# Cross-attention and a routed FFN: routing of a batch spread over four steps, scatters three-three-two, row copies as transfers

**Profiler page.** How to read it: one execution, slowest core, us unless ns; L and a number is a source line. 1 busy time by engine, 2 the same in 40 slices (tenths; PEclk the granted TensorE clock), 3 DMA queues, 4 the chain that set the end, 5 groups by cost and what they waited for, 6 DMA issues and landing times. The chain is left out here.

```text
span 780.8 us, 14883 instructions
## 1 busy us (share of the span) xinstructions
PE 664.9 (85%) x3963; PEld 517.8 (66%) x3964; DVE 473.0 (61%) x1602; ACT 386.3 (49%) x1451; POOL 409.6 (52%) x435
## 2 busy tenths in 40 slices
PE   4899888889889888889851399999999999999575
PEld 3467656656656556666530298888888888899364
DVE  0666877777777778777756155555555555555174
ACT  1366655665656565556530155555555555555000
POOL 1221455655556655556655356666666676667200
PEclk9999999999999999999995599999999999999798
DMA  9999622212222122222146655556666566542598
GB/s 286 225 198 172 175 81 94 91 65 88 81 81 101 64 91 77 84 88 94 55 136 197 182 147 165 164 166 163 165 166 169 148 165 170 156 105 63 219 423 326
DMA packets 67382, 114.91 MB, mean 147 GB/s; under 512 B 13699, under 2 KB 53083, under 8 KB 64992
## 3 DMA queue, kind: packets, MB, share of 16 engines
q1 hardware_dynamic: 52000, 80.90, 39.0%
q0 software_dynamic: 15360, 33.74, 11.7%
HBM read 70.20 MB, written 52.76 MB: 157 GB/s over the span
## 5 line engine op out<-in xcount | busy, mean ns | idle before, releaser
L514 POOL DMA_INDIRECT parts<-scratch,idt x192 | 188.1, 980 | 102.0 <-issue 82.7
L461 POOL DMA_INDIRECT rows<-wdn,slots x120 | 117.8, 981 | 42.4 <-issue 33.4
L848 DVE TENSOR_SCALAR idt<-xt,skip 128x1 int32<-128x1 f32 x192 | 41.1, 214 | 139.2 <-ACT act_ L605 138.9
L482 POOL TENSOR_TENSOR wdn<-wdn 128x256 f32<-128x256 f32 x64 | 47.0, 734 | 136.6 <-DVE wdn L701 136.0
L577 ACT ACTIVATE wdn<-pS,wdn 128x128 f32<-128x128 f32 x256 | 90.3, 374 | 0.0
L1052 PE MATMUL pE<-wgu,xtT 128*128 x384 | 79.5, 330 | 0.0
L1052 PE MATMUL pS<-wgu,xtT 128*128 x384 | 78.5, 327 | 0.0
L942 PEld LDWEIGHTS pS<-wdn 128*128 128x128 f32 x512 | 68.1, 194 | 14.7 <-issue 11.2
L927 PE MATMUL pQ<-wdn 96*128 96x512 f32 x128 | 73.7, 658 | 0.4 <-ACT wdn L570 0.4
L942 PE MATMUL pS<-wdn 128*128 128x128 f32 x512 | 68.2, 277 | 0.0
L997 PE MATMUL pY<-wdn 128*128 128x256 f32 x256 | 66.8, 383 | 0.3 <-ACT wdn L548 0.3
(11 more groups left out here) (190 smaller groups left out, 1411.9 us busy)
## 6 DMA issues: line engine op xcount, KB each, us to landing
xt<-rows SPq DMA_DIRECT2D x192, 129.0 KB, 2.4
wgu<-in_w_gu SPq DMA_DIRECT2D x16, 768.0 KB, 4.0
wgu<-parts SPq DMA_DIRECT2D x12, 1024.0 KB, 16.6
rows<-xt SPq DMA_DIRECT2D x8, 1032.0 KB, 14.6
wdn<-parts SPq DMA_DIRECT2D x4, 1024.0 KB, 29.3
parts<-scratch,idt POOLq DMA_INDIRECT x192
wdn<-in_w_down SPq DMA_DIRECT2D x7, 384.0 KB, 5.1
wdn<-in_ctx SPq DMA_DIRECT2D x16, 128.0 KB, 2.1
```

The costliest lines, as they stand in the source:

```text
L461: nc.gpsimd.indirect_dma_start(rows.ap(), bass.IndirectOffsetOnAxis(ap=slots[:, a, k:k + 1], axis=0), outrow[a][:, k, :], None).then_inc(S ...
L482: nc.gpsimd.tensor_tensor(qs[:, gg % 2, :, LAT:P], ropet[:, 0], ropet[:, 1], ALU.add).then_inc(S["rope_set"][gg], 1)
L514: nc.gpsimd.indirect_dma_start(parts.ap(), bass.IndirectOffsetOnAxis(ap=idt[:, t % XB:t % XB + 1], axis=0), yt[:, p, :], None, bounds_chec ...
L848: V.tensor_scalar(idt[:, t % XB:t % XB + 1], xt[:, t % XB, IDC:IDC + 1], skipr[:, bass.ds(n * UNROLL + t, 1)], None, ALU.add)
```

**Starting point.**

- median of three runs: 778.46 us
- the profiled execution: 782.9 us, span 780.8 us
- TensorE busy, whole span: 664.9 us (85%)
- 100 to 390 us (attention, steady): TensorE 254.21, VectorE 214.35, ScalarE 174.59, GpSimd 165.82 us busy of 290
- 390 to 420 us (last routing): TensorE 12.32 us busy of 30
- 475 to 740 us (experts): TensorE 253.89 us busy of 265

**Task.**

```python
x = x + xattn(layernorm(x), ctx, seg, ...)   # 16 heads; keys k with seg-8 <= k <= seg
x = x + ffn(layernorm(x), ...)               # 64 experts, 8 chosen per token

# xattn (q = layernorm(x), kv = ctx)
kv_c = kv @ W_kvc;  q_c = q @ W_dq
scores = (q_nope . k_nope + rope(q_rope) . rope(k_rope)) * scale
scores = where((k_ids <= seg) & (k_ids >= seg - 8), scores, -1e30)
out = (softmax(scores) @ v) @ W_o
# ffn
probs = softmax(x @ W_router)
top_w, top_idx = top_k(probs, 8);  top_w = top_w / sum(top_w)
hmid = silu(x @ W_gate[e]) * (x @ W_up[e]) * weight[e]
out = sum over the chosen e of hmid @ W_down[e]
```

**Modification.** The masks of all 16 batches are made once at the start and multiplied by a scaled identity. ScalarE normalises x and copies the key's latent part, VectorE did both before. The eight copies of a row are made by a transfer on SyncE's queue, not by GpSimd. VectorE's routing block is cut into `find_slots` (step 2), `pick` (step 3) and `fill_rows` (step 0 of the next batch). GpSimd issues the scatters three, three and two in steps 0, 1 and 2, where it issued four and four in steps 0 and 1.

```diff
+            def copy_rows(b, d):
+                a = own(b, d)
+                sp.wait_ge(S["xrow_set"], after(b, d))
+                if a:
+                    sp.wait_ge(S["prefilled"], 9 * 16)
+                else:
+                    need(sp, S["sent"], at(b, d) * (TOPK * 16))
+                sp.dma_start(outrow[a][:, :, 0:D], xrow[:, :].unsqueeze(1).to_broadcast([P, TOPK, D])).then_inc(S["xcopy_set"], 16)
...
+                if g == 3 and live(b, -2) and not own(b, -2):
+                    copy_rows(b, -2)
+                if isinstance(b, int) and b == NB + 1 and g == 0:
+                    copy_rows(b, -2)
...
-                nc.gpsimd.tensor_copy(outrow[a][:, :, 0:D], xrow[:, :].unsqueeze(1).to_broadcast([P, TOPK, D])
-                                      ).then_inc(S["xcopy_set"], 1)
...
+                if live(b, -3) and not own(b, -3):
+                    if isinstance(b, int) and b >= NB:
+                        choices = {0: range(4), 1: range(4, TOPK)}.get(g)
+                    else:
+                        choices = {0: range(3), 1: range(3, 6), 2: range(6, TOPK)}.get(g)
+                    if choices and not (isinstance(b, int) and b > NB):
+                        send(b, -3, choices)
...
-                if g < 2 and live(b, -3):
-                    if isinstance(b, int) and b == NB + 1:
-                        if g == 0:
-                            send(b, -3, range(EARLY, TOPK))
-                    else:
-                        send(b, -3, range(g * TOPK // 2, (g + 1) * TOPK // 2))
...
-            for g in range(2):
-                step(NB + 2, g)
+            for b in range(NB + 1, NB + 3):
+                send(b, -3, range(TOPK))
...
+            def norm(b):
+                nc.scalar.activation(xn, xall[:, bass.ds(b, 1), :].rearrange("p b d -> p (b d)"), ACT.Identity,
+                                     bias=shift[:, bass.ds(b, 1)], scale=rstd[:, bass.ds(b, 1)]).then_inc(S["xn_set"], 1)
...
+                if g == 2 and live(b, 0):
+                    need(act, S["z_mm"][NG - 1], at(b, 0))
+                    nc.scalar.activation(kval, ktok[:, 0:LAT], ACT.Copy).then_inc(S["kval_set"], 1)
...
+            V.tensor_tensor(apart, const("kidx").unsqueeze(1).to_broadcast([P, NB, P]),
+                            segmid[:, :].unsqueeze(2).to_broadcast([P, NB, P]), ALU.subtract).then_inc(S["mask_set"], 1)
+            dve.wait_ge(S["mask_set"], 1)
+            V.tensor_tensor(apart, apart, apart, ALU.mult).then_inc(S["mask_set"], 1)
+            dve.wait_ge(S["mask_set"], 2)
+            V.tensor_scalar(mask, apart, (0.5 * LOOKBACK + 0.5) ** 2, None, ALU.is_gt).then_inc(S["mask_set"], 1)
...
-            def send_rows(b):
+            def find_slots(b):
...
                 V.max(slot8[:, :], placem).then_inc(S["slot8_set"], 1)
+
+            def pick(b):
...
                 V.tensor_tensor(picked[:, :, :], picked[:, :, :], prob.unsqueeze(1).to_broadcast([P, TOPK, NE]),
                                 ALU.mult).then_inc(S["picked_set"], 1)
+
+            def fill_rows(b, d):
+
+                a = own(b, d)
                 dve.wait_ge(S["picked_set"], after(b, d))
                 V.reduce_sum(w8[:, :], picked[:, :, :], AX.X).then_inc(S["w8_set"], 1)
+                if a == 0:
+                    need(dve, S["sent"], at(b, d) * (TOPK * 16))
...
-                dve.wait_ge(S["xcopy_set"], after(b, d))
+                dve.wait_ge(S["xcopy_set"], after(b, d) * 16)
...
+                if g == 0 and live(b, -3) and not (isinstance(b, int) and b > NB):
+                    fill_rows(b, -3)
...
-                    send_rows(b)
+                    find_slots(b)
...
+                if g == 3 and live(b, -2):
+                    pick(b)
+                    if own(b, -2):
+                        fill_rows(b, -2)
...
-                    T.matmul(pS[:, :], identb[:, :], bias[:, :].unsqueeze(1).to_broadcast([P, GH, P]), start=True, stop=True)
+                    T.matmul(pS[:, :], identb[:, :], mask[:, bass.ds(at(b, d), 1), :].to_broadcast([P, GH, P]), start=True, stop=True)
```

More of the change, by code:

```diff
@@ L121, in build @@
         wkr = early[0:LAT, 12800:12800 + ROT]
+        apart = early[:, 13312:13312 + NB * P].rearrange("p (b c) -> p b c", b=NB)
+        MASK_AT = NE - 4
+        mask = wgu[:, MASK_AT:NE, :, :].rearrange("p e k f -> p (e k f)")[:, 0:NB * P // 2].bitcast(BF16).rearrange("p (b c) -> p b c", b=NB)
         gathered = [early[:, h * TOPK * D:(h + 1) * TOPK * D] for h in range(12)] + \
@@ L142, in build @@
         segf = sb("segf", [P, NB])
-        seglo = sb("seglo", [P, NB])
-        biast = short(2, P)
-        bias = sb("bias", [P, P], BF16)
+        segmid = sb("segmid", [P, NB])
+        shift = sb("shift", [P, NB])
         identb = sb("identb", [P, P], BF16)
@@ L219, in build @@
                   "inT_mm inT_ev qk_mm qc_ev k_ev krope_b ktok_set kT_mm kT_ev kval_set "
-                  "bias_b bias_set "
+                  "mask_set shift_set "
                   "y_mm x2_set st2 mv2_set var2 rstd2_set xrow_set x2T_mm x2T_ev lg_mm lg_ev top_set rest_set ntop_set "
@@ L382, in step @@
                         sp.wait_ge(S["fold2_mm"], FOLDS)
-                    sp.dma_start(wgu[:, bass.ds(b * 4, 4), :, :], w_gu[:, bass.ds(b * 4, 4), :, :]).then_inc(S["ld_gu"], 16)
+                    if not own(b, 0):
+                        sp.dma_start(wgu[:, bass.ds(b * 4, 4), :, :], w_gu[:, bass.ds(b * 4, 4), :, :]).then_inc(S["ld_gu"], 16)
+                if isinstance(b, int) and b == NB and g == 1:
+                    sp.wait_ge(S["s_mm"][NG - 1], NB)
+                    sp.dma_start(wgu[:, MASK_AT:NE, :, :], w_gu[:, MASK_AT:NE, :, :]).then_inc(S["ld_gu"], 16)
+                if g == 3 and live(b, -2) and not own(b, -2):
+                    copy_rows(b, -2)
+                if isinstance(b, int) and b == NB + 1 and g == 0:
+                    copy_rows(b, -2)
             schedule(sp, step)
@@ L436, in _ @@
             pool.wait_ge(S["ld_const"], 16)
-            nc.gpsimd.tensor_copy(identb[:, :], const("ident")).then_inc(S["casts"], 1)
+            nc.gpsimd.tensor_scalar(identb[:, :], const("ident"), -NEG, None, ALU.mult).then_inc(S["casts"], 1)
             nc.gpsimd.tensor_copy(trib[:, :], const("tri")).then_inc(S["casts"], 1)
@@ L449, in _ @@
             rsqrt(0)
-            EARLY = 1
             def send(b, d, choices):
@@ L462, in send @@
                                                  outrow[a][:, k, :], None).then_inc(S["sent_end" if a else "sent"], 16)
[L464 to L470, removed]
-                else:
-                    need(pool, S["sent"], at(b, d) * (TOPK * 16))
-                passed(pool)
-                nc.gpsimd.tensor_copy(outrow[a][:, :, 0:D], xrow[:, :].unsqueeze(1).to_broadcast([P, TOPK, D])
-                                      ).then_inc(S["xcopy_set"], 1)
             def step(b, g):
@@ L525, in _ @@
         def _(act):
+            def norm(b):
+                nc.scalar.activation(xn, xall[:, bass.ds(b, 1), :].rearrange("p b d -> p (b d)"), ACT.Identity,
+                                     bias=shift[:, bass.ds(b, 1)], scale=rstd[:, bass.ds(b, 1)]).then_inc(S["xn_set"], 1)
+            act.wait_ge(S["shift_set"], 1)
+            norm(0)
             act.wait_ge(S["inT_mm"], 1)
@@ L557, in step @@
                     nc.scalar.activation(qs[:, gg % 2, :, 0:LAT], q4[:, :, 0:LAT], ACT.Copy).then_inc(S["q_lat"][gg], 1)
+                if g == 1 and live(b, 1):
+                    if isinstance(b, int) and b < 2:
+                        act.wait_ge(S["shift_set"], (2, len(STATS))[b])
+                    act.wait_ge(S["inT_mm"], after(b, 0)) if live(b, 0) else None
+                    norm(at(b, 1))
+                if g == 2 and live(b, 0):
+                    need(act, S["z_mm"][NG - 1], at(b, 0))
+                    nc.scalar.activation(kval, ktok[:, 0:LAT], ACT.Copy).then_inc(S["kval_set"], 1)
                 if g == 2 and live(b, -2):
@@ L620, in _ @@
             dve.wait_ge(S["segf_set"], 1)
[L621 to L625, removed]
+            V.tensor_scalar(segmid[:, :], segf[:, :], -0.5 * LOOKBACK, None, ALU.add).then_inc(S["segf_set"], 1)
             def statistics(n):
@@ L636, in statistics, with shifts @@
                 V.tensor_scalar(mv[:, first:end, 1], mv[:, first:end, 1], EPS, None, ALU.add).then_inc(S["var_set"], 1)
+            def shifts(n):
+                first, end = STATS[n]
+                dve.wait_ge(S["rstd_set"], n + 1)
+                V.scalar_tensor_tensor(shift[:, first:end], mv[:, first:end, 0], -1.0, rstd[:, first:end], ALU.mult, ALU.mult
+                                       ).then_inc(S["shift_set"], 1)
             statistics(0)
-            dve.wait_ge(S["rstd_set"], 1)
-            norm(0)
+            shifts(0)
             dve.wait_ge(S["segf_set"], 2)
             dve.wait_ge(S["ld_const"], 16)
```

(43 more changed lines are left out.)

**Predicted.** TensorE, busy 254 of 290 us, sets the attention stage's pace, so only its waits count: 17 us off the rotated queries' wait and 11 off the other two, 28 in all. 778.5 - 28 gives 750 us, range 738 to 768.

**Outcome.** The changed kernel took 788.5 us (median of 6 runs, 787.82 to 789.12); the kernel before, run beside it, 781.38 us (median of 6). The ratio is 1.01, with a 95% interval of 1.0077 to 1.0122: slower by about 1%, where 750 us was forecast. The profiled execution took 788.16 us, its span is 786.3 us.

What follows compares the result with a forecast made beforehand.

Steps and rivals of the forecast that it cites:

- the attention stage: From 100 to 390 us: TensorE's three waits, together 35.7 us, were to shrink by 28 us.
- the tail: After the attention stage: it keeps its 24 scatters in series, so no gain or loss was counted.
- one deadline for the copy: Row copy in each attention batch: issued about 7 us before VectorE needs it, taking some 5 us.
- The scatters' share: Attention stage: three scatters a step need 4.5 us, not 5.7; 17 of 20.6 us waiting for rotated queries go.
- VectorE's burst: Attention stage: VectorE's routing burst falls by about 3 us; 11 of 15.1 us waiting for scores and keys go.
- The transfer's time: Row copy as a 1 MB transfer behind the 768 KB weight load: some 5 us.
- The opening: Start of the kernel: the masks fit into VectorE's idle time before the folded weights arrive.
- The named way to the other side: Each batch: copy waits for last scatters, 4 us late, net 1 us lost, about 790 us; slower by over 1%: 0.08.

**Why the prediction was wrong.**

The forecast was 750 us, faster; measured were 788.5 us, 1% slower. Two steps failed above all: the attention stage, which was to give 28 us, gave 3.8, as VectorE stood behind the new transfer; and the tail after it, counted at nothing, grew by 9.0 us.

- **Main cause: the buffer that the transfer reads.** The forecast had one deadline for the copy, the end of the filling of the rows: "issued about 7 us before VectorE needs it". But the normalised row is one buffer, the transfer's source, and VectorE must overwrite it at the start of step 0. In one batch it was ready to at 251.4 us, 4.5 us after the issue at 246.9; the transfer had landed by 253.3. VectorE stood 1.9 us in every batch (23.1 us in twelve), TensorE 1.6 (19.2 us in twelve batches). With a second buffer as the transfer's source, and nothing else added but VectorE's write to it, the kernel took 762.74 us in place of 788.5, though the transfer still took 6.4 us; in the profiles the attention stage is 23.0 us shorter with it, the tail 3.8. With the copies back on GpSimd (about 2 us each) it took 766.93. So the change without this wait is faster than the kernel before (781.75).
- **The scatters' share was half right.** With three scatters to a step in place of four, "17 of 20.6 us" of TensorE's wait for the rotated queries were to go. It fell to 13.9 us in the changed kernel, and is 15.8 even with the second buffer: the wait in step 2 is gone, that in step 1 stays at about 1.3 us a batch. The filling ends in the middle of step 0 (at 255.7 us in the batch just named), the three scatters begin only then (256.5), and the rotation of step 1 still waits behind them. The term was oversized by about 10 us.
- **VectorE's burst: right.** With VectorE's routing spread over three steps, the waits for normalised scores and rotated keys (9.5 and 5.6 us) went entirely; 11 of 15.1 had been counted. The reduction forecast for the whole stage was there to be had: with the second buffer a batch takes 21.55 us, before it took 23.70; over thirteen batches that is 28 us. That this is just the forecast's 28 is partly luck: of the 23.7 us over eleven batches 17.7 are idle time of TensorE, and 6.0 are busy time (228.5 before, 222.5 with the buffer, for 1399 matmuls in both), which the forecast had not counted and whose cause is open.
- **The transfer's time was sized too small.** Put at "some 5 us", it is 6.2 behind the weight load and 4.9 in the tail.
- **The opening: right.** The masks of all batches, made at the start, were to cost nothing: the first four matmuls of the attention's output end at 44.8 us, before at 45.6.
- **The tail was wrong.** It "keeps its 24 scatters in series, so I count nothing there": from the end of the attention's output to the first transpose of the experts' stage it grew from 40.7 to 49.7 us. The count of scatters was right, their start was not. The copy of the rows of batch 14, the last but one, waits for the last scatters to land, its transfer takes 4.9 us, only then can the last row be written, and batch 14's rows are filled behind the choice of experts for batch 15. Before, they were filled first. With the last two copies on GpSimd and the filling put first again, the tail is 41.5 us and the kernel takes 780.98 us.
- **The named way to the other side had the right engine and the wrong tally.** For about 790 us it had VectorE standing behind a transfer that starts only when the last scatters have landed, and each batch 1 us longer. VectorE did stand, and SyncE waits about 1 us a batch for the scatters; but this only ate the gain of the stage, a period of 23.36 us in place of 23.70, and did not make the stage longer. The time beyond the kernel before came from the tail, so that 790 lies near the measured 788.5 is luck.

**What to carry to other kernels.**

When a copy moves from an engine to a transfer, its source and its target are both held until it lands: here 6.2 us (issue to landing) in place of the 2.2 of GpSimd's copy. List every later write to either buffer, and take as the deadline the first of them in the order of its engine, not the last use of the copy. In a drain at the end, look for what stands ahead of the first link of the serial chain, also when the number of links stays the same.

**What the runs showed of the hardware.**

- In the traces of all eight kernels the 114th scatter (the second of batch 14) starts 1.83 or 1.84 us after the landing of the 113th, though the program has no wait for that landing there (after the change: landed by 425.47 us in the trace's records, next start 427.29). Elsewhere scatters that follow each other directly start 0.3 us after the end of the one before. Why this one waits is open; what it costs depends on how long the 113th takes to land: 6.5 us after the change, when a transfer of rows and loads of weights were issued just ahead of it, 2.8 with all copies on GpSimd.
- With the changed kernel's scatters issued four and four, in two steps, a wait of 2.88 us of TensorE was followed by 6.5 us at a granted clock of 0.50, the 1.2 GHz level, and the kernel took 835.5 us. Of its ten waits of that length between 100 and 390 us seven came with such a fall. In the changed kernel, with waits up to 1.8 us, the clock stayed at 1.00 from 100 to 390 us. With the last two copies on GpSimd and the filling first, it fell once between 110 and 390 us (at 281.5), soon after a wait of 1.91 us. So the length of a wait does not settle it alone. The Trainium skill's page "TensorE: Matmul & The Clock Gate", section "Part 1: The HAM clock gate (the "warmup" mystery)", describes a half-rate state of that clock; the trace agrees, with 0.50.
